# Masks of eight experts spread by broadcast transfers, expert outputs copied in under them, the second norm split into a first tile and the rest, queries placed later in step 0

## The edit

The `pick` products, ScalarE's mask copies and VectorE's multiply and add are replaced: eight transfers spread the rows of `chosen_T` over 128 partitions, and one predicated copy for each expert writes its output into `y_T` where its mask is set. ScalarE computes `h_hi` for every chunk; GpSimd rounds the `w1` of experts 3 to 7. The bias `b2` is added by products into the token-side bank. The second norm, its transposes and the second queries run for tile 0 first and tiles 1 to 3 afterwards, the second part's query product inside the first pair's scores. In the opening VectorE makes half of the first `qd_hi`; the remaining queries of the first attention and a memset move from ahead of step 0 into it, and GpSimd's work for batch 2 goes behind a memset.

```diff
-            return name == "w1_parts" or e < 3
+            return e < 3
...
+            sp.wait_ge(sem("chosen_T"), 1)
+            for e in range(E):
+                if e >= MASKS:
+                    sp.wait_ge(sem("mix_done"), e - MASKS + 1)
+                sp.dma_start(chosen_sb[:, e % MASKS, :], chosen_T[e:e + 1, :].bitcast(fp32).unsqueeze(1).to_broadcast([1, 128, NTOK]))\
+                    .then_inc(sem(f"mask{e % MASKS}"), 16)
...
+            def experts_to_tokens():
+                pe.wait_ge(sem("chosen_T"), 1)
                 for k in range(NTT):
...
+                    mm(bank[MBANK if k else OBANK][0:TT, D * k:D * k + D], chosen_T[:, TT * k:TT * k + TT].bitcast(fp32),
+                       la("b2")[0:E, :], start=(k < 2), stop=False, skip_group_check=True)
+                pe.wait_ge(sem("moe_y"), 1)
+                for k in range(NTT):
+                    last = mm(bank[MBANK if k else OBANK][0:TT, D * k:D * k + D], y_T[:, TT * k:TT * k + TT], ident,
+                              start=False, stop=True, skip_group_check=True)
...
-                    mm(bank[6 + e % 2][:, 0:NTOK], pick[:, e:e + 1].to_broadcast([E, 128]), chosen_T[:, :],
-                       start=True, stop=True).then_inc(sem("chosen_mm"), 1)
...
-            ctx_transposes(12, 18)
-            keep_warm(8, bank[4])
-            transpose_x("ln2")
-            keep_warm(2, bank[4])
-            pe.wait_ge(sem("ln2_xT"), 1)
             pe.wait_ge(sem("folded"), 1)
-            mm(bank[6][:, 0:NTOK], wqk1[:, :], x_T[:, :], start=True, stop=True).then_inc(sem("qt_mm"), 1)
+            ctx_transposes(12, 15)
+            keep_warm(4, bank[4])
+            second_norm_transposed(0)
+            ctx_transposes(15, 17)
+            second_queries(0)
+            second_norm_transposed(1)
+            ctx_transposes(17, 18)
+            keep_warm(4, bank[4])
...
+                    if (p, j) == (0, 1):
+                        second_queries(1)
...
-                if act_rounds(n):
-                    if n > LAG:
-                        act.wait_ge(sem("down_mm"), n - LAG)
-                    A(h_hi[:, n % (LAG + 1), :], bank[n % 4][:, 0:NTOK], ACT.Gelu, bias=b1).then_inc(sem("h_hi"), 1)
+                if n > LAG:
+                    act.wait_ge(sem("down_mm"), n - LAG)
+                A(h_hi[:, n % (LAG + 1), :], bank[n % 4][:, 0:NTOK], ACT.Gelu, bias=b1).then_inc(sem("h_hi"), 1)
...
-                if n >= LAG + 2 and (n - LAG) % FC == 3:
-                    copy_mask((n - LAG) // FC)
...
+                if part == 0:
+                    q = q_hi[:, 0:SQ].bitcast(fp32).unsqueeze(1).to_broadcast([128, H // 2, SQ])
+                    mask = ea("mask").unsqueeze(2).to_broadcast([128, H, SQ])[:, 0:H // 2, :]
+                    V.tensor_tensor(qd_hi[:, 0, :].rearrange("p (h q) -> p h q", h=H)[:, 0:H // 2, :], q, mask, ALU.mult)\
+                        .then_inc(sem("qd_hi_first"), 1)
...
-            queries(1)
-            V.memset(bank[OBANK][:, :], 0.0).then_inc(sem("o_zero"), 1)
             for b in range(NB - 1):
                 if b > 0:
                     out_to_sbuf(b - 1)
                 row_maxima(b, 0, NORM_AT)
                 if b > 0:
                     normalise(b - 1, bank[5])
+                else:
+                    queries(1)
+                    V.memset(bank[OBANK][:, :], 0.0).then_inc(sem("o_zero"), 1)
                 row_maxima(b, NORM_AT, SROWS)
...
-                    round_weights(e + 3, w1_sb[:, :], w1_hi, "w1_parts", "up_mm")
...
-                dve.wait_ge(sem("chosen_sb"), e + 1)
-                V.tensor_tensor(chosen_y, bank[4 + e % 2][:, 0:NTOK], chosen_sb[:, e % 2, :], ALU.mult)\
-                    .then_inc(sem("mul_done"), 1)
-                dve.wait_ge(sem("mul_done"), e + 1)
-                last = V.tensor_tensor(y_T[:, :], y_T[:, :], chosen_y, ALU.add)
...
+                dve.wait_ge(sem(f"mask{e % MASKS}"), 16 * (e // MASKS + 1))
+                V.copy_predicated(y_T[:, :], chosen_sb[:, e % MASKS, :].bitcast(mybir.dt.uint32), bank[4 + e % 2][:, 0:NTOK])\
+                    .then_inc(sem("moe_y" if e == E - 1 else "mix_done"), 1)
...
+            add_experts(range(0, 1), bank[OBANK], 1)
+            add_experts(range(1, NTT), bank[MBANK], 2)
+            normalise_rows("ln2", range(0, 1), 1)
+            normalise_rows("ln2", range(1, NTT), 2)
```

More of the change, by code:

```diff
@@ L104, in flamingo_kernel @@
         chosen_T = sb("chosen_T", [E, NTOK], f32r)
-        pick = sb("pick", [E, E], f32r)
         den1 = sb("den1", [128, 2, 3])
@@ L141, in flamingo_kernel @@
         h_lo = at("h_lo", KST1 + 8960, [128, LAG + 1, NTOK], f32r)
-        chosen_sb = at("chosen_sb", KST1 + 17920, [128, 2, NTOK])
-        chosen_y = at("chosen_y", KST1 + 21504, [128, NTOK])[:, :]
+        MASKS = 4
+        chosen_sb = at("chosen_sb", QS, [128, MASKS, NTOK])
         w1_hi = at("w1_hi", QD, [128, 3, F], f32r)
@@ L255, in k_count @@
             return 16 * 12 * (b // 2 + 1) - (0 if b % 2 else 16 * 4)
-        def act_rounds(n):
-            return n % 4 != 0
         def dve_rounds(name, e):
-            return name == "w1_parts" or e < 3
+            return e < 3
         def piece1_bank(n):
@@ L313, in body @@
                     load_ctx(ctx_nat[:, par, :], n, f"ctx_loaded{par}")
+            sp.wait_ge(sem("qd_hi_first"), 1)
             sp.wait_ge(sem("qd_hi_done"), 1)
@@ L365, in transpose_x, with second_norm_transposed, second_queries @@
                 last.then_inc(sem(f"{name}_xnT"), 1)
-            def back_to_tokens(name, src):
-                pe.wait_ge(sem(f"{name}_y"), 1)
+            LN2_PARTS = (range(0, 1), range(1, NTT))
+            def experts_to_tokens():
+                pe.wait_ge(sem("chosen_T"), 1)
                 for k in range(NTT):
-                    last = tp(bank[MBANK][0:TT, D * k:D * k + D], src[:, TT * k:TT * k + TT], ident)
-                last.then_inc(sem(f"{name}_yT"), 1)
+                    mm(bank[MBANK if k else OBANK][0:TT, D * k:D * k + D], chosen_T[:, TT * k:TT * k + TT].bitcast(fp32),
[4 more added lines that the diff above has]
+                              start=False, stop=True, skip_group_check=True)
+                    if k in (0, NTT - 1):
+                        last.then_inc(sem("moe_yT"), 1)
+            def second_norm_transposed(part):
+                pe.wait_ge(sem("ln2_xn"), part + 1)
+                for k in LN2_PARTS[part]:
+                    last = tp(bank[MBANK if k else OBANK][:, TT * k:TT * k + TT], xn[:, k, :], ident[0:TT, 0:TT])
+                last.then_inc(sem("ln2_xnT"), 1)
+            def second_queries(part):
+                ks = LN2_PARTS[part]
+                at = slice(TT * ks[0], TT * (ks[-1] + 1))
+                pe.wait_ge(sem("ln2_xT"), part + 1)
+                mm(bank[MBANK if part else OBANK][:, at], wqk1[:, :], x_T[:, at], start=True, stop=True).then_inc(sem("qt_mm"), 1)
             pe.wait_ge(sem("ones"), 1)
@@ L481, in row_chunks @@
                     c, m = row_block(b, u)
+                    if u == 0 and b < 0:
+                        pe.wait_ge(sem("qd_hi_first"), 1)
+                    if u == (3 if b < 0 else 0):
+                        pe.wait_ge(sem("qd_hi_done"), b + 2)
                     if u == 0:
-                        pe.wait_ge(sem("qd_hi_done"), b + 2)
                         wait(pe, sem("row_placed_a"), b + 1)
@@ L654, in ctx_transposes @@
                             pe.wait_ge(sem(f"pair_loaded{p}"), 64)
+                    if n == 19:
+                        pe.wait_ge(sem("qt_pad"), 2)
                     if n == 12:
@@ L704, in down @@
                     pe.wait_ge(sem("w2_parts"), e + 1)
-                    if e == 1:
-                        pe.wait_ge(sem("acc_b2"), 1)
                     if e >= 2:
[L708 to L711, removed]
-                    mm(bank[6 + e % 2][:, 0:NTOK], pick[:, e:e + 1].to_broadcast([E, 128]), chosen_T[:, :],
-                       start=True, stop=True).then_inc(sem("chosen_mm"), 1)
+                        pe.wait_ge(sem("mix_done"), e - 1)
                 bk = bank[4 + e % 2][:, 0:NTOK]
@@ L734, in _ @@
                     up(n)
[L735 to L738, removed]
                 if n >= LAG:
                     down(n - LAG)
-            back_to_tokens("moe", y_T)
-            ctx_transposes(12, 18)
-            keep_warm(8, bank[4])
-            transpose_x("ln2")
-            keep_warm(2, bank[4])
-            pe.wait_ge(sem("ln2_xT"), 1)
-            pe.wait_ge(sem("folded"), 1)
-            mm(bank[6][:, 0:NTOK], wqk1[:, :], x_T[:, :], start=True, stop=True).then_inc(sem("qt_mm"), 1)
+            experts_to_tokens()
+            pe.wait_ge(sem("folded"), 1)
+            ctx_transposes(12, 15)
[6 more added lines that the diff above has]
+            keep_warm(4, bank[4])
             def pair_scores(p):
@@ L757, in pair_scores @@
                     pe.wait_ge(sem("ctx1_T"), 18)
+                if p == 1:
```

(61 more changed lines are left out.)

## The computation

```python
x = x + tanh(g_xattn[0]) * L0_xattn(layernorm(x), ctx, ctx)        # 16 heads, 8 batches x 56 queries x 1500 keys
x = x + tanh(g_ffn[0]) * L0_ffn(layernorm(x))
x = x + tanh(g_xattn[1]) * L1_xattn(ctx, ctx, layernorm(x))        # "second norm" feeds these queries
x = x + tanh(g_ffn[1]) * L1_ffn(layernorm(x))
...
# L0_ffn
probs = softmax(x @ Wr); expert = argmax(probs); p_max = max(probs)
outs = vmap(lambda w1, b1, w2, b2: gelu(x @ w1 + b1) @ w2 + b2)(W1, b1, W2, b2)     # every expert, every token
out = p_max * einsum('te,etd->td', one_hot(expert, 8), outs)
```

## Baseline

| what | value |
|---|---|
| time, median of 3 executions | 351.05 us (349.7 to 353.61) |
| profiled execution, time / span | 350.3 us / 348.4 us |
| busy over the span: PE, DVE, ACT, POOL | 92%, 67%, 62%, 36% |
| busy of 10 us between 246 and 256 us (experts): PE, DVE, ACT, POOL | 9.39, 9.86, 7.63, 6.56 us |
| busy of 10 us between 276 and 286 us (second norm): PE, DVE, ACT, POOL | 7.93, 2.70, 3.02, 1.28 us |
| busy of 30 us between 0 and 30 us: PE, DVE, ACT, POOL | 24.97, 21.55, 13.58, 24.73 us |
| granted TensorE clock in each of these stretches | 1.00 |

### Its profile

The page is one execution under the profiler, slowest core; times in us unless marked ns, Lnnn a source line. Parts: engine busy times, 40 slices in busy tenths (PEclk is TensorE's granted clock), DMA queues, the critical chain, the costliest instruction groups (busy, mean ns, idle before and its releaser), DMA issues.

```text
span 348.4 us, 8382 instructions
## 1 busy us (share of the span) xinstructions
PE 320.2 (92%) x3382; PEld 256.7 (74%) x3382; DVE 234.0 (67%) x441; ACT 216.7 (62%) x339; POOL 125.4 (36%) x133
## 2 busy tenths in 40 slices
PE   7797999999999999999999888999988788998984
PEld 7466878888887887788777777778776645767883
DVE  6688767757858677578586463479999733334964
ACT  3544777568666775775666376977766536444564
POOL 6898547249353262362300181044561200001100
PEclk9999999999999999999999999999999999999998
DMA  8299937939759479288493854900000000000001
GB/s 226 59 223 245 239 87 165 244 88 235 186 138 223 111 182 236 80 205 196 121 208 84 273 153 129 225 2 2 1 0 0 2 0 2 0 3 3 0 2 26
DMA packets 15242, 40.10 MB, mean 115 GB/s; under 512 B 3978, under 2 KB 8202, under 8 KB 15204
## 3 DMA queue, kind: packets, MB, share of 16 engines
q1 hardware_dynamic: 13588, 35.16, 41.1%
q0 software_dynamic: 1328, 4.00, 4.7%
q10 hardware_dynamic: 288, 0.41, 0.4%
HBM read 18.13 MB, written 0.23 MB: 53 GB/s over the span
## 4 chain that ended last, share of the span: by engine, by line
PE 65%; DVE 21%; ACT 7%; issue 5%; POOL 2%; DVEq 0%; ACTq 0%; POOLq 0%
PE bank L417 11%; PE bank L494 10%; PE banks L470 9%; DVE rowmax L1233 8%; PE bank L404 5%; PE bank L393 4%; PE banks L762 3%; PE bank L866 2%; DVE h_lo L1318 2%; ACT probs L972 2%; PE bank L717 2%; PE bank L398 1%; PE bank L425 1%; PE banks L393 1%; PE bank L718 1%
## 5 line engine op out<-in xcount | busy, mean ns | idle before, releaser
L1233 DVE TENSOR_REDUCE rowmax<-bank 128x1 f32<-128x500 f32 x168 | 108.8, 676 | 26.0 <-PE bank L494 24.2
L972 ACT ACTIVATE probs<-banks 125x896 f32<-125x896 f32 x96 | 85.1, 917 | 35.0 <-PE bank L417 21.4
L494 PE MATMUL bank<-k_hi,qd_hi 128*128 128x500 f32 x168 | 69.7, 451 | 5.4 <-DVE rowmax L1233 2.1
L470 PE MATMUL banks<-q_st,k_st 97*125 97x224 f32 x384 | 59.3, 283 | 2.1 <-ACT probs L972 1.0
L470 PEld LDWEIGHTS banks<-q_st,k_st 97*125 97x125 f32 x384 | 52.5, 188 | 9.9 <-ACT probs L972 4.3
L494 PEld LDWEIGHTS bank<-k_hi,qd_hi 128*128 128x128 f32 x168 | 29.6, 189 | 18.6 <-DVE rowmax L1233 11.5
L417 PE MATMUL bank<-probs,v_aug 125*18 125x112 f32 x1536 | 41.5, 260 | 1.0 <-ACT probs L972 1.0
L417 PEld LDWEIGHTS bank<-probs,v_aug 125*18 125x18 f32 x1536 | 35.4, 98 | 8.7 <-ACT probs L972 5.8
L1547 POOL CAST k_hi<-k_f 128x500 fp32r<-128x500 f32 x21 | 12.6, 600 | 71.8 <-ACT k_f L904 66.8
L1610 POOL TENSOR_TENSOR w_lo<-w_sb,w_hi 128x512 fp32r<-128x512 f32 x16 | 22.7, 1425 | 28.9 <-DVE w_hi L1264 28.5
L1534 POOL TENSOR_TENSOR k_lo<-k_f,k_hi 128x500 fp32r<-128x500 f32 x24 | 30.0, 1252 | 4.2 <-ACT k_f L904 1.1
(11 more groups left out here) (248 smaller groups left out, 565.8 us busy)
## 6 DMA issues: line engine op xcount, KB each, us to landing
k_st<-k_hi SPq DMA_DIRECT2D x64, 187.5 KB, 4.8
ctx_nat<-ctx_in SPq DMA_DIRECT2D x9, 672.0 KB
k_st<-k_lo SPq DMA_DIRECT2D x28, 187.5 KB, 6.0
ctx<-ctx_in SPq DMA_DIRECT2D x6, 672.0 KB
w_sb<-w_in POOLq DMA_DIRECT2D x4, 512.0 KB, 8.1
q_st<-qd_hi SPq DMA_DIRECT2D x64, 28.0 KB, 1.9
late<-late_in POOLq DMA_DIRECT2D x1, 861.5 KB, 8.6
q_st<-qd_lo SPq DMA_DIRECT2D x28, 28.0 KB, 2.2
```

Of the source, the lines that this page charges most:

```text
L470: last = mm(bank[2 * (t % 2) + g // 2][0:KT, GC * (g % 2):GC * (g % 2) + GC], k_st[par][0:97, g, KT * t:KT * t + KT], q_st[0:97, par, GC * ...
L494: mm(bank[row_bank(b, u)][:, 0:CH], qd_hi[:, o, 128 * c:128 * c + 128], k_hi[:, o, CH * m:CH * m + CH], start=True, stop=True).then_inc(se ...
L972: A(probs[0:KT, (NT * b + t) % RING, :].rearrange("p (a c) -> p a c", a=2), ps_all[0:KT, 2 * (t % 2):2 * (t % 2) + 2, 0:2 * GC], ACT.Exp). ...
L1233: V.tensor_reduce(rowmax[:, NCH * c + m:NCH * c + m + 1], bank[row_bank(b, u)][:, 0:CH], AX.X, ALU.max)\
```

## Forecast, written ahead of the run

VectorE was taken to set the pace among the experts. Savings of 7.8 us (experts), 1.3 us (norm) and 0.5 us (opening and step 0) sum to 9.6 us: 351.05 - 9.6 gives about 341.5 us, between 337 and 346.5.

## Measured

Run time went up by 6.7%.

The changed kernel takes 374.33 us (372.39 to 377.11, four executions) against 350.78 us for the kernel before beside it; the ratio is 1.067, with a 95% interval of 1.063 to 1.071. Its profiled execution took 372.39 us with a span of 370.6 us. The forecast was 341.5 us.

The account below looks back on a forecast made before the run.

Parts of the forecast that it names:

- the gain of the experts: Among the experts: VectorE loses work, an expert takes 5.5 us instead of 6.72, 1.2 us saved in about six and a half periods, 7.8 us.
- the strongest way to the other side: Masks land later than an expert's output, experts keep 6.72 us, step 0's values wait 2 us more: 353 us; slower 0.03.
- The split norm: Behind the experts: scores start 2 us earlier, 0.7 us goes back to the query product inside them, 1.3 us saved.
- The opening and step 0: TensorE's 1.17 us wait for row maxima goes, values wait in mid-step, first rows come earlier: 0.5 us saved in all.
- this wait: In mid-step 0 the values wait for the same VectorE work and its memset; counted only within the 0.5 us.

## Afterwards

### Why the prediction was wrong

**The main cause.** The change spreads each expert's mask by a transfer that reads one partition 128 times, and with all 16 DMA engines at work on it such a transfer moved 27 GB/s: 224 KB take 8.3 us, eight take 66 us, and the last expert's output waits for the last of them. With the same transfers reading 128 partitions the time was 340.55 us instead of 374.33 us, and a mask landed in 2.3 us. The kernel before with nothing but the broadcast masks took 375.77 us. Half the bytes in as many packets landed in half the time.

The Trainium skill agrees: "SBUF — State Buffer", section "Door 1: The DMA port swizzle", gives SBUF 16 ports for transfers at about 27.2 GB/s each, with partitions 0 to 3 on one port measured at 27.6 GB/s. The trace agrees with that rate, 27 GB/s from a row in one of partitions 0 to 7. It also points to the group of partitions, and not the single one, as the limit. From one of partitions 0 to 3 to the next the masks came 8.5 to 9.1 us apart, but where the queue passed from partition 3 to 4 it was 6.8 us, with 101 GB/s in one microsecond; half-length masks had one such microsecond there too, with 86 GB/s. No run chose the rows' partitions to test this.

**The step that failed.** The prediction put the gain of the experts at 7.8 us, an expert at 5.5 us, and gave the wait of the new copy for its mask no term in that sum. It did name the masks, "each read from one partition", as the strongest way to the other side, but with a chance of 0.03 for being slower, and it let an expert merely keep its 6.72 us in that case (353 us, which also leaves out the 1.3 us that it had counted for the norm). The masks then came 8.0 us apart on average. A row for the nearest transfer was on the page of before: 187.5 KB of stacked keys, read from 32 partitions, landed in 4.8 us. Scaled by bytes, a mask would take some 6 us, which is already more than the 5.5 us forecast for an expert. That the keys read 32 partitions where a mask reads one was not priced.

**What was right without that step.** With the masks read from 128 partitions, 9.6 us were saved against the kernel before beside it (350.14 - 340.55), as much as the forecast sum of 9.6 us. That is chance: its three terms were each off, and the errors cancelled. They are read from that run:

- The experts gave 9.6 us instead of 7.8. From the start of the copy of the chosen experts to the last mix it took 46.2 us before (226.71 to 272.94) and 36.7 us there (227.15 to 263.81). In the middle of them an expert took 5.2 us, not 5.5: TensorE was busy all of the last 36 us, its products starting every 0.205 us, 24 for an expert or 4.9 us. VectorE's remainders did stretch as GpSimd rounded more weights, to 0.98 us on average, but VectorE no longer set the pace. The predicated copy took 0.66 us, against 0.63 us counted.
- The split norm gave 0.4 us instead of 1.3. From the first transpose back to tokens to the first scores it was 7.30 us instead of 8.84, so 1.5 us and not 2. The query product inside the first pair's scores gave 0.9 us of it back. Another 0.2 us went at the start, where the bias products were still running when the last copy had ended.
- The opening and step 0 cost about 0.5 us instead of giving 0.5. The opening gave 0.6 us (the first scores at 30.11 us, 30.70 us before; 29.89 us in the changed kernel itself), but the values in step 0 then waited 2.84 us for the moved queries and their memset. The prediction had named this wait and given it no price of its own.

**The clock.** In the changed kernel the granted clock averaged 0.86 between 228 and 295 us. It was at its lower level of 1.2 GHz (0.50) between 249 and 251 us, for example, where a product took 0.57 us instead of 0.37, after TensorE had stood idle for a mask for 3.27 us. It is not the cause of the loss: the transfers alone pace the chain there. What it adds is small. From the first transpose back to tokens to the first scores it took 8.1 us, 7.30 us at full clock.

### What to carry to other kernels

A transfer that spreads one partition's row over 128 is priced by the bytes it writes over the rate at which that source is read, here 27 GB/s, and not by what the 16 DMA engines move elsewhere. When work is moved from compute engines to transfers, give the transfer a row of its own in the sum, from the nearest transfer in the trace that reads as few partitions, and compare it with the pace of its consumer, 8.3 us against 5.2 us here. A product with a one-hot column (0.46 us on TensorE) and a copy of 0.54 us on ScalarE had done the same job in the kernel before.

### What the runs showed of the hardware

DMA engines that are 85 to 89% busy can be moving little: in the changed kernel the busy share stood that high while the masks moved at 27 GB/s, and between 0 and 30 us a share of 0.67 went with 177 GB/s. The share must be read beside the GB/s.

The granted clock also fell where no mask was waited for. With half-length masks it was 0.66 between 280 and 290 us, with 0.50, its lower level of 1.2 GHz, from 282 to 288 us. TensorE had been busy 8.92 of the 10 us before. With masks read from 128 partitions the same products came 2.2 us earlier: TensorE was busy 8.92 of 10 us there too (268 to 278 us), and the clock stayed at 1.00 behind them. The lower level cost 2.5 us in one pair's scores. The busy share does not tell the two apart; what tipped it was not tried.
